# Sixteen 32x32 tiles of TensorE taken in another order, and two sums of VectorE taken ahead of its add

## The diff under test

The loops over r and q change places in all four nests of PE. The row tile of the array is given by the partitions of the inputs, the column tile by the partitions of the output. Before, four products in a row go to four row tiles of one column tile; after, to four column tiles of one row tile. DVE calls `reduce_partials` in rounds 0 and 1 of layer 1 ahead of the round's add, instead of after the round's add and transposes. What is computed stays the same.

```diff
@@ conv0
                 for t in range(NTAP):
                     side, i = t // TAPS, t % TAPS
-                    for q in range(QUADS):
-                        for r in range(QUADS):
+                    for r in range(QUADS):
+                        for q in range(QUADS):
                             k = SLOTS * q + EACH * f + side
...
                 for side in range(SIDES):
-                    for q in range(QUADS):
-                        for r in range(QUADS):
+                    for r in range(QUADS):
+                        for q in range(QUADS):
@@ DVE, layer 1
                 for f in range(ROUNDS):
                     if p and f == 0:
                         take_bias(1, p - 1)
+                    if p < IMAGES and f == ODDS_SUM - 1:
+                        reduce_partials(1, p)
                     if p < IMAGES and f == ODDS_SUM:
                         variance(1, p)
+                    if p + 1 < IMAGES and f == EVENS_SUM - 1:
+                        reduce_partials(0, p + 1)
                     if p + 1 < IMAGES and f == EVENS_SUM:
                         variance(0, p + 1)
                     if p:
                         add(1, p - 1, f)
...
                     if p:
                         turn_out(p - 1, f)
-                    if p < IMAGES and f == ODDS_SUM - 1:
-                        reduce_partials(1, p)
-                    if p + 1 < IMAGES and f == EVENS_SUM - 1:
-                        reduce_partials(0, p + 1)
```

## The computation

```python
# x: (64, 256, 256, 16); u, v: (16, 3); w: (16, 16); b: (16,), one set for each layer
def _conv(inputs, u, v, w, b):
    kern = jnp.einsum('lj,lk,li->ijkl', u, w, v)          # 3x3, 16 -> 16 channels
    out = lax.conv_general_dilated(inputs, kern, window_strides=(1, 1), padding='SAME',
                                   dimension_numbers=('NHWC', 'HWIO', 'NHWC'))
    return jax.nn.relu(out + b)

def _gn(v, G=8, eps=1e-5):                                 # mean and variance over H, W and 2 channels
    g = v.reshape(B_, H_, W_, G, C_ // G)
    m, s = jnp.mean(g, axis=(1, 2, 4), keepdims=True), jnp.var(g, axis=(1, 2, 4), keepdims=True)
    return ((g - m) / jnp.sqrt(s + eps)).reshape(v.shape)

x = x + _conv(_gn(x), L0...)
x = x + _conv(_gn(x), L1...)
```

## The kernel as it stood

| | |
|---|---|
| time, median of 3 runs | 5166.48 us (5156.98 to 5170.72) |
| time of the profiled execution | 5165.69 us |
| its span | 5163.9 us |
| PE busy | 4731.3 us, 92%, 139776 products |
| weight loads of PE busy | 2677.6 us, 52% |
| DVE, ACT, POOL busy | 2715.9 (53%), 2198.9 (43%), 1261.3 us (24%) |
| granted clock of PE, mean of the span | 0.967 of full speed |
| idle of PE just before the small products, L292 | 391.7 us |
| ps_y products: L379; L337 | mean 645 ns each; 598 ns each |
| DMA | 108 GB/s, 31.8% of the 16 engines |

### Its profile

The page is one execution under the profiler, slowest core; times in us unless marked ns, Lnnn a source line. Parts: engine busy times, 40 slices in busy tenths (PEclk is TensorE's granted clock), DMA queues, the critical chain, the costliest instruction groups (busy, mean ns, idle before and its releaser), DMA issues.

```text
span 5163.9 us, 291702 instructions
## 1 busy us (share of the span) xinstructions
PE 4731.3 (92%) x139776; PEld 2677.6 (52%) x139776; DVE 2715.9 (53%) x3148; ACT 2198.9 (43%) x2242; POOL 1261.3 (24%) x1093
## 2 busy tenths in 40 slices
PE   6999999999999999999999999999999999999999
PEld 3555555555554555555555555555554555555555
DVE  4555555555555555555555555555555555555554
ACT  4343443444434434444344443443434434434343
POOL 3231222322212223122232231222312222222120
PEclk9999999999999999999999999999999999999999
DMA  3333333333333333333333333333333333333322
GB/s 113 102 108 109 105 113 106 112 109 106 113 106 105 113 106 109 109 110 109 106 112 109 110 108 109 102 116 104 110 105 110 111 104 112 109 102 117 103 84 97
DMA packets 542288, 555.89 MB, mean 108 GB/s; under 512 B 16432, under 2 KB 541104, under 8 KB 541104
## 3 DMA queue, kind: packets, MB, share of 16 engines
q1 hardware_dynamic: 541104, 537.22, 31.8%
HBM read 268.72 MB, written 268.44 MB: 104 GB/s over the span
## 4 chain that ended last, share of the span: by engine, by line
PE 88%; issue 9%; ACT 0%; DVE 0%; ACTq 0%; DVEq 0%
PE ps_y L379 35%; PE ps_y L337 26%; PE ps_x L404 11%; PE ps_x L359 9%; PE ps_y L341 4%; PE ps_y L311 2%; PE ps_x L292 1%; PE ps_x L302 0%; ACT relu L459 0%; PE ps_y L317 0%; ACT relu L462 0%; DVE result L564 0%; DVE pixels L579 0%; ACTq L457 0%; DVEq L95 0%
## 5 line engine op out<-in xcount | busy, mean ns | idle before, releaser
L379 PE MATMUL ps_y<-odds,scaled 32*32 32x512 f32 x49152 | 1876.0, 645 | 3.8 <-issue 0.5
L337 PE MATMUL ps_y<-evens,scaled 32*32 32x512 f32 x46080 | 1741.9, 598 | 11.6 <-issue 2.4
L379 PEld LDWEIGHTS ps_y<-odds,scaled 32*32 32x32 f32 x49152 | 879.0, 106 | 820.2 <-issue 414.8
L564 DVE TENSOR_TENSOR result<-ps_x,relu 128x2048 f32<-128x2048 f32 x256 | 586.7, 2292 | 1170.1 <-PE ps_x L404 920.7
L567 DVE TENSOR_TENSOR odds<-ps_x,relu 128x2048 f32<-128x2048 f32 x256 | 586.8, 2292 | 1125.7 <-PE ps_x L359 874.2
L462 ACT ACTIVATE relu<-ps_y,bias 128x2048 f32<-128x2048 f32 x256 | 503.7, 1968 | 1567.4 <-PE ps_y L379 1416.0
L337 PEld LDWEIGHTS ps_y<-evens,scaled 32*32 32x32 f32 x46080 | 816.7, 103 | 608.0 <-issue 185.5
L273 POOL TENSOR_TENSOR fold<-fold,evens 128x1024 f32<-128x1024 f32 x384 | 844.2, 2198 | 567.3 <-DVE evens L551 490.3
L459 ACT ACTIVATE relu<-ps_y,bias 128x2048 f32<-128x2048 f32 x256 | 503.6, 1967 | 932.4 <-PE ps_y L311 493.7
L404 PE MATMUL ps_x<-odds,constants 32*32 32x512 f32 x16384 | 776.7, 606 | 0.0
L359 PE MATMUL ps_x<-evens,constants 32*32 32x512 f32 x16384 | 767.9, 596 | 0.0
(11 more groups left out here) (46 smaller groups left out, 1513.3 us busy)
## 6 DMA issues: line engine op xcount, KB each, us to landing
out<-pixels SPq DMA_DIRECT2D x512, 512.0 KB, 3.5
raw<-in_x SPq DMA_DIRECT2D x256, 512.0 KB, 3.9
raw<-in_x SPq DMA_DIRECT2D x128, 576.0 KB, 4.2
raw<-in_x SPq DMA_DIRECT2D x128, 448.0 KB, 3.5
parameters<-in_params SPq DMA_DIRECT2D x2, 96.5 KB, 2.0
constants<-in_consts SPq DMA_DIRECT2D x1, 81.0 KB, 2.1
```

The source lines that it names most:

```text
L337: done = nc.tensor.matmul(ps_y[part, r, :], w0[rows, t * Q:(t + 1) * Q], N0[rows, k:k + EACH, i:i + HQ], start=(t == 0), stop=(t == NTAP - 1))
L379: done = nc.tensor.matmul(ps_y[Q * r:Q * (r + 1), q, :], w1[p % 2][Q * q:Q * (q + 1), t * Q:(t + 1) * Q], t1[Q * q:Q * (q + 1), k:k + EACH ...
L564: nc.vector.tensor_tensor(T2[:].rearrange("p q k h -> p q (k h)"), ps_x[:], R[:], ALU.add).then_inc(added, 1)
```

## Forecast, written ahead of the run

The prediction took PE to bound the kernel. It summed a saving of 8.8 us an image, over 63 images 555 us: 5166 - 555 = 4611 us, given as 4610 us, range 4520 to 4780.

## Timing with the edit

Faster: a run takes 9.1% less time than it did.

The kernel after the change took 4697.09 us (median of 4 runs, 4691.83 to 4702.13), the kernel before 5164.54 us beside it. The ratio is 0.9095, with a 95% interval of 0.9079 to 0.9112: 467 us, or 9.05%, less. The forecast was 4610 us.

A forecast was written before the change was run, and what follows sets the result against it.

The forecast's parts named there:

- The sums would fall into free time of DVE, and both idles would go: Layer 1, rounds 1 and 2: reductions ahead of the add use DVE's waiting time, removing PE idles of 2.01 and 3.60 us.
- More goes than the idle, since PE runs slowly after standing still: Layer 1: rounds 1 and 2 exceed round 3 by 9.64 us; 5.61 is idle, the rest mostly slow PE (clock 0.967).
- 0.8 us for the small products: Layer 1, rounds 1 and 2: 0.4 us kept in each for the small products, which take 0.33 us and need issuing.
- a tap 0.87 us: PE's products: a tap takes 0.87 us for its 32 instructions, with all 16 tiles running at once in either order.
- The order of the tiles is neutral: PE's four loop nests: swapping r and q changes no time, since each tile gets the same work in each tap.
- The way to slower: Each of 64 taps or residual sides an image gains a 0.21 us gap: 860 us in all, about 5470 us; slower 0.08.

## Review

### Why the prediction was right, and which term was too large

**The main cause: PE no longer waits for late statistics, and no longer loses its clock behind the wait.** DVE now takes two small sums ahead of its add, in time in which it waited anyway. With that move alone the kernel took 4700.4 us, with the whole change 4697.1, before 5164.5. PE's idle time ahead of the small products (L292) fell from 391.7 us to 43.2, all of it at the start of the launch. PE takes these products in the middle of rounds 1 and 2 of layer 1, each round being a quarter of an image's work in that layer; the first waited 2.0 us for its sums in each image, the second 3.6.

**How the 467 us divide.** With the sums still late, but PE's waits partly filled with products that nobody reads, the clock stayed full and the kernel took 5044.3 us against 5182.4 beside it: a ratio of 0.9735 (0.9722 to 0.9748), which is 137 us of 5164.5. That is what the half clock behind the idle times costs, 29% of the gain. The kernel before shows the same by itself: in round 1 the wait was 2.0 us in every image, but the clock fell behind it in only 18 of 63, and those rounds took about 12.7 us where most of the others took about 11.1. The other 330 us are the waits themselves: the trace before has 348 us of idle time at L292 beyond what the launch's start costs, and 17 us came back as slightly longer rounds elsewhere. The Trainium skill (TensorE: Matmul & The Clock Gate, Terms) puts the penalty at the throttled time times the share of pulses left out; by this page, an estimate for the 318 us of half clock that went with the filling is 159 us. The run measured 137, so it is near and somewhat high here. Part of the difference is that PE was busy for only 303 of the 317 us at half clock in the middle of the trace.

**The sums would fall into free time of DVE, and both idles would go.** Right. With only the sums of the odds early (those that round 1 waited for), the kernel took 5014.6 us and round 2 kept its 14.3 us; with both early, PE goes from the third tap to the small products without a stop.

**More goes than the idle, since PE runs slowly after standing still.** Right in kind, too large in size, and it is the term that missed. The saving was summed as 8.8 us an image, the excess of rounds 1 and 2 over a plain round (9.64 us, read from one image) less 0.8 us for the small products. In that image the clock fell in both rounds (0.76 and 0.77 in the stretches behind the idle times). Over all 63 images it fell in round 1 only 18 times; the two rounds took 26.04 us together in the mean, an excess of 8.68 us over two plain rounds of 8.68. After the change they still exceed two such rounds by 1.05 us (I had allowed 0.8), so they gave 7.63 us an image and not 8.8. A further 0.27 us an image was given back in the other rounds. Together that is 1.4 us, over 63 images 90 us: 4610 became 4697. That the image I read was one of the 18 was chance. The prediction also gave a tap 0.87 us, which holds for the first taps of a round only: eight sets of 32 instructions take 8.68 us, 1.09 each. Nothing in the forecast rests on it.

**The order of the tiles is neutral.** Right for this kernel: 4697.1 us with it and 4700.4 without, ratios 0.9095 and 0.9098. It wasn't neutral in the kernel before, where the new order alone gave 1.0062 (1.0037 to 1.0087). With PE's waits filled, new and old order gave 0.9739 and 0.9735, so its price showed only together with the idle times and the low clock; 48 us more at half clock (392 instead of 344) would explain about 24 of its 30 us. Why the clock falls more often in that order I can't say: in round 1 it fell in 24 of 63 images instead of 18.

**The way to slower, products or weight loads of one row tile holding each other up, did not come.** The weight loads at the start of a round show it. Kernel before, then kernel after (timeline: start us, us, engine, instruction):

```profile
2509.28 0.24 PEld L337 LDWEIGHTS ps_y<-evens,scaled 32*32 32x32 f32 x32 [0.97 <-ACT relu L459]
2509.28 6.15 PE L337 MATMUL ps_y<-evens,scaled 32*32 32x512 f32 x180
```

```profile
2502.70 0.24 PEld L337 LDWEIGHTS ps_y<-evens,scaled 32*32 32x32 f32 x32 [0.94 <-ACT relu L459]
2502.71 6.15 PE L337 MATMUL ps_y<-evens,scaled 32*32 32x512 f32 x180
```

After the change, four tiles in a row belong to one row tile, and still all 32 loads start within 0.24 us, less than one product's 598 ns, and the round's products take 6.15 us as before. The Trainium skill (TensorE: Matmul & The Clock Gate, Part 3, The mechanism) says that weight loads overlap with running products only when the row groups differ; it also says that a load into the background weight buffer may be taken early. With 16 products on four row tiles, loads ran here beside products of their own row tile in both orders, so the first sentence alone does not describe these traces, and the measurement decides.

### What to carry to other kernels

When the busiest engine waits in the middle of its work for a tiny result, look at what its producer does first: here sums of about 0.6 and 1.2 us stood behind an add and two transposes, and moving it ahead of them was worth 9%. An idle time of PE can cost more than its length, since the clock may fall behind it; price it by stretches of the trace with their granted clock, and by many of them, because the clock doesn't fall in every one. A filling of the wait with spare products tells the two parts apart.

### What the runs showed of the hardware that was not expected

A short idle time is enough to lose the clock, some of the time. In the kernel before, PE's idle time of 2.0 us in round 1 was followed by half clock in 18 of 63 images, and the idle time of 3.6 us in round 2 in all 62 that have one (14.37 us a round in the mean, against 12.77 with the wait partly filled and the clock full). With only the sums of the odds moved ahead, it was 52 of 62 in round 2.

One tiny sum became eight times as long when it moved. It adds two columns of SBUF (L599): its mean was 245 ns before and is 2014 ns after. The groups before and after, then the timeline of the kernel after, round 0 of layer 1:

```profile
L599 DVE TENSOR_TENSOR sums<-sums 128x1 f32<-128x1 f32 x64 | 15.7, 245 | 2.2
L599 DVE TENSOR_TENSOR sums<-sums 128x1 f32<-128x1 f32 x64 | 128.9, 2014 | 2.2
...
2525.16 6.87 POOL L273 TENSOR_TENSOR fold<-fold,evens 128x1024 f32<-128x1024 f32 x3 [4.42 <-DVE evens L551]
2525.17 0.14 DVE L598 TENSOR_REDUCE sums<-partial_relu 128x1 f32<-128x4 f32 x1
2525.34 2.02 DVE L599 TENSOR_TENSOR sums<-sums 128x1 f32<-128x1 f32 x1
...
2527.40 0.16 DVE L600 TENSOR_REDUCE sums<-partial 128x1 f32<-128x4 f32 x1
...
2529.51 2.29 DVE L564 TENSOR_TENSOR result<-ps_x,relu 128x2048 f32<-128x2048 f32 x1 [1.95 <-PE ps_x L404]
```

It ends 2.20 us after POOL's first fold began, and one of the three folds there takes 2.3 us: DVE seems to have stood until that fold was over. The Trainium skill (SBUF — State Buffer, SBUF: two separate sides) says that a DVE instruction with two SBUF inputs and a GpSimd instruction that reads SBUF take a shared port in turn, each for its whole length, whichever starts first; the trace agrees, though no run here took the fold away. It costs nothing on the path: DVE still waits 1.95 us before its add (L564).
